# Relative attention: half of the subtraction of the row maxima moved from VectorE to GpSimd, with new lane sequences

**Trace summary.** The page is one execution under the profiler, slowest core; times in us unless marked ns, Lnnn a source line. Parts: engine busy times, 40 slices in busy tenths (PEclk is TensorE's granted clock), DMA queues, the critical chain, the costliest instruction groups (busy, mean ns, idle before and its releaser), DMA issues.

```text
span 1669.1 us, 31285 instructions
## 1 busy us (share of the span) xinstructions
PE 1317.5 (79%) x12472; PEld 950.8 (57%) x12472; DVE 1006.2 (60%) x2966; ACT 833.1 (50%) x1551; POOL 342.6 (21%) x685
## 2 busy tenths in 40 slices
PE   4778884587676789986886988887687988877768
PEld 3455553355454558754664766654466775555658
DVE  4865565455675655576675646566765545675752
ACT  0345663135345874335557462535775343467662
POOL 4143430211121121122112121211212112112210
PEclk9879996598897979997795999897798988877979
DMA  7200004006400002023200002220200032220000
GB/s 241 90 1 1 2 2 178 0 2 153 100 2 1 1 3 55 14 50 80 57 9 3 1 16 52 65 65 1 64 1 4 1 84 47 65 63 2 1 2 6
DMA packets 75221, 66.13 MB, mean 40 GB/s; under 512 B 3444, under 2 KB 71236, under 8 KB 74820
## 3 DMA queue, kind: packets, MB, share of 16 engines
q1 hardware_dynamic: 74788, 64.10, 14.5%
q10 hardware_dynamic: 288, 0.03, 0.0%
HBM read 37.84 MB, written 26.21 MB: 38 GB/s over the span
## 4 chain that ended last, share of the span: by engine, by line
PE 49%; ACT 13%; DVE 12%; issue 3%; DMA 3%; POOL 1%; SPq 0%; DVEq 0%; POOLq 0%
PE own L815 7%; PE own L807 6%; PE own L677 5%; PE core L625 4%; DVE nmax L1026 4%; PE core L658 3%; PE own L797 3%; PE own L560 2%; ACT sx L1395 2%; PE core L638 2%; PE core L604 2%; PE own L803 2%; DMA sx<-shift 1%; ACT L1582 1%; ACT sx L1464 1%
## 5 line engine op out<-in xcount | busy, mean ns | idle before, releaser
L1395 ACT ACTIVATE sx<-core 128x1024 f32<-128x1024 f32 x160 | 157.6, 1023 | 166.8 <-PE core L658 138.1
L1137 DVE SCALAR_TENSOR_TENSOR x<-own,gate,x 128x128 f32<-128x128 f32 x384 | 132.2, 347 | 132.0 <-PE own L815 101.1
L1617 POOL TENSOR_SCALAR rs<-mv 128x1 f32<-128x1 f32 x192 | 45.5, 237 | 740.6 <-DVE mv L994 740.4
L1026 DVE TENSOR_REDUCE nmax<-core 128x16 f32<-128x2048 f32 x64 | 146.5, 2289 | 56.9 <-PE core L625 56.4
L815 PE MATMUL own<-later,pT 128*128 128x128 f32 x1024 | 146.7, 290 | 29.4 <-ACT pT L1429 29.1
L677 PE MATMUL own<-sx,v 128*32 128x128 f32 x3072 | 131.2, 307 | 42.3 <-ACT sx L1395 39.1
L815 PEld LDWEIGHTS own<-later,pT 128*128 128x128 f32 x1024 | 131.5, 201 | 43.6 <-ACT pT L1429 36.0
L807 PEld LDWEIGHTS own<-xnT,later 128*128 128x128 f32 x1024 | 140.3, 198 | 6.6 <-issue 1.6
L807 PE MATMUL own<-xnT,later 128*128 128x128 f32 x1024 | 139.8, 281 | 0.0
L1429 ACT ACTIVATE pT<-own 128x512 f32<-128x512 f32 x128 | 76.3, 597 | 118.4 <-PE own L807 118.2
L677 PEld LDWEIGHTS own<-sx,v 128*32 128x32 f32 x3072 | 85.6, 120 | 83.3 <-ACT sx L1395 54.5
(11 more groups left out here) (299 smaller groups left out, 2708.6 us busy)
## 6 DMA issues: line engine op xcount, KB each, us to landing
sx<-shift SPq DMA_DIRECT2D x64, 256.0 KB, 4.8
shift<-sx SPq DMA_DIRECT2D x32, 384.0 KB, 4.8
shift<-pT SPq DMA_DIRECT2D x32, 384.0 KB, 4.7
coefs<-in_butterfly SPq DMA_DIRECT2D x18, 512.0 KB, 6.0
later<-in_later SPq DMA_DIRECT2D x1, 7207.5 KB, 19.4
first<-in_first SPq DMA_DIRECT2D x1, 1058.0 KB
out<-x_all SPq DMA_DIRECT2D x16, 64.0 KB, 1.5
wide_in<-in_wide SPq DMA_DIRECT2D x1, 512.0 KB
```

The costliest lines, as they stand in the source:

```text
L1026: nc.vector.tensor_reduce(spare_columns(nmax[u]), core[:, :].rearrange("q (g p j k) -> q g p j k", g=4, p=PLANES, j=2), AX, ALU.max, negat ...
L1137: return nc.vector.scalar_tensor_tensor(out=x[u][:, :], in0=y, scalar=gate[u][:, e:e + 1], in1=x[u][:, :], op0=ALU.mult, op1=ALU.add)
L1395: nc.scalar.activation(halves_of(sx[u])[:, half], halves_of(core)[:, half], ACT.Exp, scale=HSCALE)\
```

**Timings so far.**

| | before |
|---|---|
| time, median of 3 runs | 1670.43 us (1668.29 to 1678.1) |
| profiled execution: its time / its span | 1670.89 us / 1669.1 us |
| TensorE busy | 1317.5 us, 79% |
| VectorE busy | 1006.2 us, 60% |
| ScalarE busy | 833.1 us, 50% |
| GpSimd busy | 342.6 us, 21% |
| mean granted TensorE clock | 0.858 |

**Task.**

```python
q = (w @ Wq.T).reshape(B, Lq, H, d_head).transpose(0, 2, 1, 3)
...
AC = jnp.einsum('bhid,bhjd->bhij', q + u_bias[None, :, None, :], k)
BD = jnp.einsum('bhid,hjd->bhij', q + v_bias[None, :, None, :], rp)
BD = _rel_shift(BD)
attn = jax.nn.softmax((AC + BD) * scale, axis=-1)
out = jnp.einsum('bhij,bhjd->bhid', attn, v)
```

**Patch.** VectorE subtracts the maxima of heads 0 to 7 only. GpSimd subtracts those of heads 8 to 15 in a stage of its own, which waits for the maxima by `att_ready` and signals TensorE by `expanded`. All lane sequences but SyncE's of the first pass are new; VectorE's for layers 1 to 3 are 16 digits shorter and GpSimd's 16 longer. The first rows of one are shown for the others.

```diff
 ORDER_OTHERS = {
     "gpsimd":
-        "123103021133022013101233002211110033013013221101320023321101201213132100102003313103312221030221"
...
+        "032012310023231103010323012231003303023221011320023131203202312210001333330012232102323003111332"
...
@@ -630,10 +630,13 @@
             def transposed_scores(self, u):
 
                 self.seen.next(scores_taken[u])
+                self.seen.next(att_ready[u])
                 for half in range(2):
-                    self.wait(shift_ready[u])
                     if half == 0:
+                        self.wait(shift_ready[u])
                         self.take_core(probs_ready[u], 2)
+                    else:
+                        self.wait(expanded[u])
                     for h in range(half * 8, half * 8 + 8):
                         last = nc.tensor.transpose(core[:, h * 128:h * 128 + 128], summed[u][:, h * 128:h * 128 + 128], ident)
                 last.then_inc(shifted_psum[u], 1)
@@ -1040,12 +1043,12 @@
                 nc.vector.tensor_tensor(grouped(summed[u]), grouped(core), shift, ALU.add).then_inc(scores_taken[u], 1)
                 yield
                 self.wait(scores_taken[u])
-                yield from self.after(nc.vector.tensor_reduce(m, s, AX, ALU.max))
-                for half in range(2):
-                    heads = slice(8 * half, 8 * half + 8)
-                    nc.vector.tensor_tensor(s[:, heads, :], s[:, heads, :], per_head(m[:, heads], SEQ), ALU.subtract)\
-                        .then_inc(shift_ready[u], 1)
-                    yield
+                nc.vector.tensor_reduce(m, s, AX, ALU.max).then_inc(att_ready[u], 1)
+                yield
+                self.wait(att_ready[u])
+                nc.vector.tensor_tensor(s[:, 0:8, :], s[:, 0:8, :], per_head(m[:, 0:8], SEQ), ALU.subtract)\
+                    .then_inc(shift_ready[u], 1)
+                yield
...
+            def subtract_maxima(self, u, i):
+
+                self.pool.wait_ge(att_ready[u], 6 * i + 2)
+                s, m = by_head(summed[u][:, :], HEADS)[:, 8:16, :], hs[u][:, 8:16]
+                nc.gpsimd.tensor_tensor(s, s, per_head(m, SEQ), ALU.subtract).then_inc(expanded[u], 1)
...
@@ -1938,6 +1947,7 @@
                         yield p.norm(u)
                         yield p.norm(u)
                         yield p.expand(u)
+                        yield p.subtract_maxima(u, i)
                         yield p.norm(u)
                         yield p.expand(u)
                         yield p.norm(u)
```

More of the change, by code:

```diff
@@ L64 @@
     "gpsimd":
-        "010132132032001133001120132330122322001010021101233122233302031100011210232213233320013102123323",
+        "010132301230021133200120133132022132001100011210233122233302031100011210232213233302031011223323",
     "sync":
@@ L68 @@
     "tensor":
-        "401320011111303010330322300201201010210233320312012313231412000131123233300121020130213220133102"
-        "002012010210212310103210002231223012032103110330132120012012230103123012033112301231213323100320"
-        "100221232012110323030130212302312201031203210331203120312013212130213023102103232113233323232233"
+        "041320011010103301031200103210103103131203032123211323223242320003211133320202012201301310123230"
+        "210010201102101123100201003221232012032311030310231200312012203103123012033112301231213323100230"
+        "100221232012032311030310212302130122030102321301023310231312130130231003212212321213233332232233"
         "33",
     "vector":
[L74 to L78, removed]
+        "013200110144030131242434440403414342441444440404240404043010103020440414141444141414141424134342"
+        "444443434344343434343422342220002222120110323301103013222311220230312210000001010201012103111111"
+        "030000220121122001122323212201013333333322232212010333332020301010003032101211311111300000220121"
+        "122001122323212201310332223333322321020123333030030000031310211121310131011221212222223232333333"
+        "3332233",
     "scalar":
-        "013201113003320020121013332012032001121133330120210322133002010212110000222313201311003122220103"
-        "10323301112321330000221212110333001322221010320333120123112302302101213333222333",
+        "012301010130032011301130320320011311222233332022201031123300201102110022100212033113003122220101"
+        "03323301112321330000221212011333003122221010302333012123113030022121233133222333",
 }
@@ L84 @@
     "gpsimd":
-        "123103021133022013101233002211110033013013221101320023321101201213132100102003313103312221030221"
-        "332100120323011303202032311013201213232100012001233330311030113322200122100313223012300122033023"
-        "23211213002011020121013330033112222320101320302121330102230132210303232232132032",
+        "032012310023231103010323012231003303023221011320023131203202312210001333330012232102323003111332"
+        "013103022030123321210300213210101123332332131200012330013103223220230311112103210230321010223132"
@@ L88 @@
+        "012100133132320320111232310003100322233022110130312102102013120303212113201231002121023102121021",
     "sync":
-        "11113330300022221011113200003333222210111130000233332222101311100002333322221032",
+        "00003333222211110323333010002222111130333320100022221111303333210000222211113021",
     "tensor":
-        "123011313013201320130221302113130231320123011312013310311021332010302130310220212130210301123023"
-        "230302102023302121100131112110111212010110310301303012131101330310310031031321032102032030133102"
@@ L93 @@
[L93 to L106, removed]
-    "vector":
[L108 to L131, removed]
@@ L132 @@
-    "scalar":
[L133 to L143, removed]
+        "023100202302130213023131023010230321320311031003003302300210331230321032101312010132032100312132"
@@ new lines @@
+        "231331201220120302012030303232303303030030323030101013032302032032003103230323210310231120203122"
+        "312110330212213212123122122121021121120131032102031030031302303123130000310303010320230230230230"
+        "232032032030230132030020132303232333323233320302030230120320320120231232130320231302221301013320"
+        "130122221131023130210312310310213013102102101131212312313211103203123131312230123313031020103123"
+        "130231030302230330330020322301030110310131020010120310232120121011220132300211323023230323133213"
@@ new lines @@
+        "332130130230213023012301230130130220132120311210303013210313203331010221303130321303123103031313"
+        "313313012303210320321302102000222302322322032301032102302310201201210211321020120032103201312012"
+        "312220310310212312012312013201321320132132101320133213112321211301201123133213212313102131132012"
+        "301310202123011202130010120002011223013020101320322023032013030232302120311303021323213212310313"
+        "203123201321301312323132233133321110320323131301310213012030301031033010010310230123031320202023"
@@ new lines @@
+        "020023320210102302132032012000312131203212013201320021021012010321202123210322201320120312012032"
+        "012310230123210312101312031110323012101321013231202130312121321012110121020130231312130231023102"
+        "130301013020301110203023022120101131203210321301012031230221023113012323201201211213312032212321"
+        "102131323121231231130320130230313030303303300000002021021021021021021012021021010202120120100212"
+        "12121212121212121212121212122111",
+    "vector":
+        "031200332201123010200230230103231022323131230110113300000020302030000010303030103003030303333333"
+        "333300031031323211113232323211111111112121212122222212121212222201010122212303030000333333003300"
+        "000020303030303020302000333333333303020302102020201201030303333030020321313131110033302020202020"
+        "312330202123232323330222222331111101000202021112121212312121212131333230302020002331303030131202"
+        "121323131020232211110030302032313131000000203010003333330232323322120131111112222220322220303220"
+        "322220230200221232020210222321333333213113131312303303002000023111121103211011233222333223012103"
+        "333333301310121033231323021113131313121212113030302003000000010000001000102121313312111231313331"
+        "322221312232201010212121222212323233322322000303033330331323122323003333333000303033000303030000"
+        "030110310312132132331313111111010101110100331212021212003020111133333030002303032303030000333300"
+        "323222103231213330303030303032323232323222220000003111110002310230013010002220222322101010101020"
+        "201230000111111111312220333233130122222222303333332320111121113113112221112123203323232212132011"
+        "111133232323333033233100012020330331232322222323232212121232211100210101111000201112102113032311"
+        "111200111111111120001330333222321200000200000001002000120322132020202011333332312333333333311111"
+        "132213111121212123232322222223232323132132303202022333312122213131030313030303011111111111111111"
```

(22 more changed lines are left out.)

**After the run.** Slower: a run takes 0.77% more time than it did.

The changed kernel is slower. Over 18 runs each it took 1683.8 us (median) against 1668.28 us; the ratio of the two is 1.0077, 95% interval 1.0055 to 1.0099. Run a second time beside an experiment it had 1.0087, interval 1.0056 to 1.0119. The profiled execution took 1678.06 us with a span of 1676.3 us, one of its shorter runs. Runs of both kernels that were far longer at a low granted clock are left out of the ratios.

A forecast was written before the change was run, and what follows sets the result against it. No engine alone was taken as the bound, but the second pass's chain between TensorE, ScalarE and VectorE, shared by four lanes. 1670.4 - 2 (priced terms) - 6 (new sequences) = 1662 us, range 1643 to 1679.

The forecast's parts named there:

- The maxima are subtracted from both halves after 2.4 us before and about 2.4 us now.: Second pass, after the maxima: 2 x 1.22 = 2.4 us before, about 2.4 us now, so nothing won for the lane itself.
- The estimate of GpSimd's own time: GpSimd's subtraction of heads 8 to 15: about 2358 ns each, 16 x 2.36 = 37.7 us on an engine that mostly waits.
- VectorE is freed of 16 x 1.22 = 19.5 us of work and turns to another lane 1.2 us earlier, which was to gain 6 us.: Second pass: 16 of 32 VectorE subtractions removed; about 5 of 16 chances count, 5 x 1.2 = 6 us gained.
- the five places that the prediction counted: Of 16 chances for VectorE to turn to another lane earlier, about 5 were counted as gaining 1.2 us each.
- The new sequences save 6 us.: Changed order of all stages: shorter waits elsewhere, -6 us, a quarter of a 26.4 us wait before adding position scores.
- the priced terms together (2 us): 6 us gained by VectorE turning earlier, against 4 us from about four delayed small variance steps on GpSimd: sum -2 us.
- The way to the other side: GpSimd's subtraction ahead of other lanes' variance steps: each of 16 costs about 1 us, order saves nothing, 1684 us.

**Why the prediction was wrong.**

It gave 1662 us with a range of 1643 to 1679; the kernel took 1683.8 us, against 1668.28 us before.

**The main cause.** VectorE and GpSimd do not make their subtractions side by side. GpSimd's starts 0.08 us after the maxima, mostly just ahead of VectorE's, and VectorE stands until it is done: the same 1024 columns took VectorE 2.77 us (median) in place of 1.22 us, and in ten of the sixteen cases its half, which TensorE needs first, was done late: 3.05 to 3.09 us after the maxima (3.90 in one), mostly in place of 1.3 to 1.4. With one wait changed, so that GpSimd starts after VectorE's half, the same kernel with the same sequences took 1663.52 us, ratio 0.9967 (0.9949 to 0.9985). With GpSimd forced ahead it took 1683.87 us, 1.0081 (1.0055 to 1.0107). Each ratio is to the kernel before on the same chip. Their difference is 0.0114 of the time, about 19 us, which is more than the whole loss.

The trace of the kernel before had shown the same already, with GpSimd on other tiles, which also says that the cause isn't that both engines work on one tile. One of its 32 subtractions, on `pT`, overlaps GpSimd's expansion of the keys into `kX` (start us, us):

```profile
1077.15 1.83 POOL L1626 TENSOR_TENSOR kX<-qk,first 128x512 f32<-128x512 f32 x1 [7.21 <-ACT qk L1382]
1078.00 2.06 DVE L1046 TENSOR_TENSOR pT<-pT,hs 128x1024 f32<-128x1024 f32 x1
```

VectorE's took 2.06 us in place of 1.22 and ended 1.08 us after GpSimd's. The same happened at 1367.66. Only the maximum of 2061 ns among the durations hinted at it, and the prediction took the median.

What the traces show agrees with the Trainium skill, "SBUF — State Buffer", section "Who interferes with whom": a VectorE instruction with two inputs in SBUF contends with a GpSimd instruction that reads SBUF, and not with one that only writes it, and the second to come is blocked for the whole of the first. Here the first to come ran 1.90 us and the other ended 1.08 us behind it; with GpSimd writing only, VectorE's took 1.21 us beside it.

**The maxima are subtracted from both halves after 2.4 us before and about 2.4 us now.** This is the step that failed. It took each engine's duration alone, as if both could run at once; the sum of the two, 1.9 + 1.2 = 3.1 us, is what the pair takes. The estimate of GpSimd's own time was high too: 1.90 us, not 2.36. The row that it came from subtracts two full operands, and here the second is one value per head, read over and over; that this is the reason wasn't tried.

**VectorE is freed of 16 x 1.22 = 19.5 us of work and turns to another lane 1.2 us earlier, which was to gain 6 us.** The opposite happened in the cases that count. The sixteen VectorE subtractions of the changed kernel add up to 36.7 us, against 40.6 us for the thirty-two before: 3.9 us freed, not 19.5. With VectorE ahead they add up to 20.2 us, which is the saving that was meant; that kernel was 5.6 us faster than the one with the new sequences and no move (1663.52 against 1669.09 us), close to the 6 us that the prediction had for this term. The size was about right for a kernel in which the two don't collide; that it was gained in the five places that the prediction counted isn't shown.

**The new sequences save 6 us.** Alone they took 1669.09 us beside 1670.99 us, ratio 0.9989 (0.9959 to 1.0019): nothing measurable. It was an estimate that no row priced, and it shifted the forecast by more than the priced terms together (2 us).

**What was left out: move and sequences don't add.** The move alone, in the old sequences, had 1.0006 (0.9976 to 1.0036), the sequences alone 0.9989, both together 1.0077 and 1.0087 in two measurements. In the old sequences TensorE mostly comes to the first half later: in 12 of the 16 cases the transposes began 3.27 us or more after the maxima anyway. In the new ones seven of the sixteen groups of transposes begin less than 3.06 us after the maxima when nothing collides, the earliest at 1.38 us; with the collision only two of the sixteen do, and the earliest of the others goes from 1.38 to 3.11 us. The chain that ended last holds VectorE's subtraction for 13.3 us with the new sequences alone and 27.0 us with both. These 13.7 us are of the size of the loss, which is an indication only: with GpSimd forced ahead that chain holds the two subtractions for 40 us together, at the same time of the kernel.

**The way to the other side** was named with 1684 us, near what was measured, and for another reason: delays of the small variance steps. That the number came near was luck. Those waits went from 71.7 us to 74.1 us in total, and with VectorE's half first, in the faster kernel, they were 80.8 us, so that mechanism didn't carry the loss.

**What to carry to other kernels.**

Before work is given to GpSimd beside VectorE, look at what both read at that moment: for two-input operations on SBUF add the two durations, and ask who starts first and whose result is needed first. If they can't overlap, let the one on the critical path go ahead by a semaphore and put the other beneath the work of a third engine (here TensorE's first eight transposes). Read the maximum of a line's durations and not only its median: the kernel before had the collision in two of 32. Test a move and its new order apart, since neither part alone showed the loss here.

**What the hardware showed that was not expected.**

The recorded starts don't tell which engine goes first. GpSimd's start stands 0.08 us after the maxima in 14 of the 16 cases, VectorE's 0.03 to 0.18 us after them in 12. On the first lane GpSimd's is 0.04 us ahead and VectorE's instruction is the long one. In the sixth case GpSimd's is 0.05 us ahead too, and it is GpSimd's that is long, as if VectorE had come first:

```profile
750.70 3.03 POOL L1638 TENSOR_TENSOR pT<-pT,hs 128x1024 f32<-128x1024 f32 x1 [14.69 <-DVE hs L1046]
750.75 1.21 DVE L1049 TENSOR_TENSOR pT<-pT,hs 128x1024 f32<-128x1024 f32 x1
```

The same case came out the same way in a second profile of the changed kernel, and one like it stands in the kernel with the move alone (GpSimd's 0.05 us ahead at 1022.34, and 3.01 us long). What decides between the two isn't known; only a semaphore settled it.

Small VectorE instructions are caught as well. In the kernel with the move alone, a multiplication of 32 columns with a median of 192 ns took ten times as long while GpSimd's half ran (timeline):

```profile
1116.16 2.93 POOL L1639 TENSOR_TENSOR pT<-pT,hs 128x1024 f32<-128x1024 f32 x1 [7.96 <-DVE hs L1046]
...
1117.26 1.88 DVE L1175 TENSOR_TENSOR hs<-hs 128x32 f32<-128x32 f32 x1
```

VectorE instructions with one full input are held up too. In the kernel before, 14 of the 192 that apply mean and variance to a tile of 128 columns (median 345 ns) took 0.87 to 1.20 us while GpSimd's expansion of the keys ran.

A GpSimd instruction that only writes isn't harmless for all. In the kernel in which GpSimd writes zeros and doesn't subtract, one such VectorE instruction took 1.17 us and ended 0.08 us after the GpSimd instruction that began behind it, while the two-input subtraction at its heels was not lengthened:

```profile
867.79 1.17 DVE L1000 TENSOR_SCALAR xn<-x,mv,rs 128x128 f32<-128x128 f32 x1
867.93 0.95 POOL L1637 MEMSET sx<- 128x1024 f32 x1 [1.60 <-DVE hs L1046]
868.04 1.22 DVE L1049 TENSOR_TENSOR pT<-pT,hs 128x1024 f32<-128x1024 f32 x1
```

Why the later subtraction shows a normal duration, starting inside the earlier one, is not settled by these records. The same 1.17 to 1.18 us stand at 806.07 and 1472.63, each with a start 0.14 us ahead of GpSimd's; it was not tried further.
